# A scores block moved behind two transposes, and its exponential moved behind their copies

## The chip, the cores and the metric

One core of a Trainium2 chip runs the whole program. The metric is the device time of one execution in microseconds (us); for the kernel before it is the median of three runs.

## The reference

Four residual layers on `x` (64 batches of 128 tokens, width 128), with a context of 64 x 77 x 128:

```
x = x + xattn0(ctx, layernorm(x), mask)   # 8 heads of 64: queries from layernormed x,
                                          # keys and values from [layernormed ctx; x] (77 + 128 rows)
x = x + ffn0(layernorm(x))                # int8-quantised 128 x 128 product
x = x + xattn1(layernorm(x), ctx)         # scores = (x We) ctx^T, softmax over the tokens, times ctx, W2^T
x = x + ffn1(layernorm(x))                # 8 experts, 128 -> 512 -> 128, one per token by argmax
```

The change lies in `xattn0`. Its core, for one batch and each head:

```
q, k = l2norm(q) * q_scale, l2norm(k) * k_scale
attn = softmax(8 * q @ k^T + mask)        # 128 queries, 77 + 128 keys
out  = attn @ v;  y = layernorm(concat_heads(out) @ Wo)
```

## The kernel before

The first stage (to about 890 us) handles one batch per round, software-pipelined over batches. The function `latent_and_route` writes one instruction stream for each engine by hand; each stream is a function `run(j, par, rho, g, inside)` that is called for every round j, and semaphores order the engines among one another. `par` is j mod 2, `rho` is (j - 2) mod 4, and g numbers groups of four batches. In every round an engine does parts of several batches: for batch j the scores, for batch j - 1 the weighted sum and the output projection, for batch j + 1 the products that give q and k, for batch j + 2 the transposes of the normalised x and context. Between these, each group of four batches gets one step of the two middle layers, chosen by `rho`. Rounds 18 to 57 run in a hardware loop (`LOOP_FROM`, `LOOP_TURNS`), ten turns of four rounds (there `inside` is true, and waits are against values in registers); the rounds before and after are written out. After this stage come the tables that sort the tokens by expert, and a second program (from about 890 us) that runs the experts.

TensorE's order in a round j is: the transposes of q and k of batch j (L1044), a piece of the middle layers, the value products (L900 to L902), another piece, the q and k products of batch j + 1, another piece, the weighted sum of batch j - 1 (`weighted`, L1062, 64 matmuls on 64-column halves), `scores(0)` (L1092), the two transposes of `xc_hat` (L1111), the four transposes of `o_n` (L1117), `scores(1)` (L1092 again), and the output projection (L1131). `scores(kt)` makes 8 matmuls, recorded as 16, on 64 rows each, alternating between the upper and lower half of the array.

Which waits stand ahead of which of these blocks:

- `scores(0)` waits for the copies of q, k and v of this batch (`q_copied`, `k_copied`, `v_copied`).
- The transposes of `xc_hat` write bank 7 of PSUM. They wait in `seven_emptied` for whoever reads bank 7 for the middle layers in this round: for rho = 1 and a group in flight that is `vs_done`, the end of four ScalarE copies `v_s` (L422), which in turn wait for VectorE's `sinv` (L734). They also wait for `hat_ready` (written in the round before) and `o_cent`.
- The transposes of `o_n` wait for `on_done` (VectorE, L814).
- `scores(1)` waits for the first exponential (`exp_done`), since its last part overwrites bank 6, which the first exponential reads.
- The output projection waits for the copy of `o_t` on ScalarE (`ot_done`, L472) and for the copies of `xc_t` (`xct_sb`).

ScalarE's order in the same stretch is: `v_s` (only rho = 1), the Ln and Exp of the rsqrt (L453, L456), the first exponential (`exps((0,))`, L444), the two `xc_t` copies (L466) that wait for the transposes of `xc_hat`, the `o_t` copy (L472), and the exponentials 1, 3 and 2. GpSimd then splits `xc_t` into `xc_hi` and `xc_lo` (L574, L576), which the products two rounds on read. VectorE scales `qk_hat` for the next round's transposes (L821) and writes the next `xc_hat` (L828).

Of the kernel before, what the change touches and what calls it, by code (L numbers as in the profile page):

```python
# [46 lines left out]
def latent_and_route(nc, x_res, ctx_res, ident, w1_all, w2_all, table, sent, padded, sorted_rows, x, ctx, mask,  # L47
# [16 lines left out]
    with ExitStack() as stack:  # L64
# [3 lines left out]
        def sem(name):  # L68
            return stack.enter_context(nc.semaphore(name))
# [159 lines left out]
        q_copied = sem("q_copied")  # L229
        k_copied = sem("k_copied")  # L230
# [3 lines left out]
        v_copied = sem("v_copied")  # L234
# [43 lines left out]
        def has(b, inside):  # L278
            return inside or 0 <= b < B
# [81 lines left out]
        def _(act):  # L361
# [10 lines left out]
            def run(j, par, rho, g, inside=False):  # L372
# [67 lines left out]
                def exps(units):  # L440

                    for n in units:
                        act.wait_ge(sim_done, 4 * j + n + 1)
                        nc.scalar.activation(prob[:, n // 2, n % 2 * INNER:(n % 2 + 1) * INNER], ps_s[n], ACT.Exp,  # L444
                                             bias=(mask_now[:, par:par + 1] if n > 1 else
                                                   neg_shift[:, 0:1])).then_inc(exp_done, 1)

                if chained(j, inside):

                    act.wait_ge(var_ready, chain(j, inside))  # L450
                    if has(j + 1, inside):
# [3 lines left out]
                    act.wait_ge(ln_done, chain(j, inside))  # L455
                    nc.scalar.activation(rs_y0[:, :], rs_ln[:, :], ACT.Exp, scale=-0.5,  # L456
                                         bias=lift_bias[:, 0:1]).then_inc(y0_done, 1)
                if has(j, inside):
                    exps((0,))
                if has(j + 2, inside):  # L460

                    act.wait_ge(xcT_done, j + 3)
                    if has(j, inside):
                        act.wait_ge(lo_done, j + 1)
                    for n in (0, 1):
                        last = nc.scalar.activation(xc_t[:, par, n, :], ps_xc[:, n * P:(n + 1) * P], ACT.Identity,  # L466
                                                    scale=ln_cols[:, 2 * n:2 * n + 1], bias=ln_cols[:, 2 * n + 1:2 * n + 2])
                    last.then_inc(xct_sb, 1)
                if has(j - 1, inside):

                    act.wait_ge(onT_done, j)
                    nc.scalar.activation(o_t[:, :], ps_ot, ACT.Copy).then_inc(ot_done, 1)  # L472
                if has(j, inside):
                    exps((1, 3, 2))

            act.wait_ge(setup_g, FIRST_G)
            run(-3, 1, 3, -3)
            act.wait_ge(ld_ln, 4 * 16)
            run(-2, 0, 0, -2)

            act.wait_ge(setup_v, SETUP_V)
            rounds(run, act)
            fill_up(act, range(SP_FILLS, E))

# [412 lines left out]
        def _(pe):  # L897
# [131 lines left out]
            def seven_emptied(j, rho, g, inside):  # L1029

                if not inside and 0 <= j < E:
                    pe.wait_ge(s["w_copied"], 2 * j + 1)
                for at, name, of in ((0, "tb_copied", g - 1), (1, "vs_done", g - 1), (2, "ctx_copied", g),
                                     (3, "ke_copied", g)):
                    if rho == at and group(of, inside):
                        after(pe, name, of, inside)

            def run(j, par, rho, g, inside=False):
# [47 lines left out]
                def scores(kt):  # L1086

                    for t in range(PAIRS):
                        cols = slice(t * P, (t + 1) * P)
                        for half in (0, 1):  # L1090
                            rows = slice(half * DH, (half + 1) * DH)
                            last = nc.tensor.matmul(ps_s[2 * kt + half][:, cols], k_t[rows, kt, cols], q_t[rows, cols],  # L1092
                                                    start=True, stop=True)
                            if t == PAIRS - 1:
                                last.then_inc(sim_done, 1)

                if has(j, inside):

                    pe.wait_ge(q_copied, j + 1)
                    pe.wait_ge(k_copied, 2 * j + 2)  # L1100
                    pe.wait_ge(v_copied, 2 * j + 2)
                    scores(0)
                seven_emptied(j, rho, g, inside)
                if has(j + 2, inside):

                    pe.wait_ge(hat_ready, j + 3)

                    if has(j - 2, inside):
                        pe.wait_ge(o_cent, j - 1)
                    for n in (0, 1):  # L1110
                        last = nc.tensor.transpose(ps_xc[:, n * P:(n + 1) * P], xc_hat[:, par, n, :], ident[:, :])  # L1111
                    last.then_inc(xcT_done, 1)
                if has(j - 1, inside):

                    pe.wait_ge(on_done, j)
                    for t in range(PAIRS):
                        last = nc.tensor.transpose(ps_ot[:, t * P:(t + 1) * P], o_n[:, t * P:(t + 1) * P], ident[:, :])  # L1117
                    last.then_inc(onT_done, 1)
# [15 lines left out]

            pe.wait_ge(setup_g, FIRST_G)
            run(-3, 1, 3, -3)
            run(-2, 0, 0, -2)
            pe.wait_ge(setup_g, SETUP_G)
            pe.wait_ge(setup_v, 4)
            nc.tensor.transpose(ps[:, 6, 0:P], mask_f[:, :], ident[:, :]).then_inc(s_maskT, 1)  # L1140
            pe.wait_ge(setup_v, SETUP_V)
            rounds(run, pe)

            after(pe, "before_done", NG - 1, False)
# [300 lines left out]
```

## Time and profile before

| | |
|---|---|
| runs | 1102.37, 1104.26, 1106.83 us; median 1104.26 |
| the profiled execution | 1102.37 us; span from first to last instruction 1100.7 us |
| mean granted TensorE clock | 0.959 |
| busy over the span | TensorE matmul 995.1 us (90%), VectorE 790.4 (72%), ScalarE 746.4 (68%), GpSimd 501.2 (46%) |

Times in the rows are microseconds from the span's start. PE is TensorE's matmul stream and PEld its weight loads, which overlap it; DVE is VectorE, ACT is ScalarE, POOL is GpSimd. The ends of matmuls are modelled, their starts are recorded. A group in the timeline merges neighbours of one line; its second number reaches from the first start to the last end.

### The profile page before, as it was taken

The numbers are of one execution on the slowest core, as the hardware profiler recorded it, in microseconds if no ns is written. First come the engines' busy times: TensorE is split into PE (matmuls) and PEld (weight loads), VectorE is DVE, ScalarE is ACT, GpSimd is POOL, SyncE is SP. The second block draws the span as 40 slices with busy tenths as digits, with TensorE's granted clock in tenths as the row PEclk, the third lists the DMA queues.
The fourth block names the chain that finished last, engine by engine and source line by source line (L and its number), as shares of the span: only waits on it lengthen the run. The fifth ranks groups of instructions, "written<-read, shape, count | busy, mean of one in ns | idle before, by whom it ended". The sixth has DMA issues, their size and how long they took to land. (4 is left out here: it accounts for less than half of the span.)

```text
span 1100.7 us, 33620 instructions
## 1 busy us (share of the span) xinstructions
PE 995.1 (90%) x11005; PEld 868.2 (79%) x11006; DVE 790.4 (72%) x2551; ACT 746.4 (68%) x1758; POOL 501.2 (46%) x1166
## 2 busy tenths in 40 slices
PE   2899999999999999999999999999998534999995
PEld 1788888888888888888888888888887434888885
DVE  4566788888888888888888888888876533555553
ACT  2787787777787777777777778777775212566663
POOL 3342334443544444344544353544434532666665
PEclk9899999999999999999999999999999556999998
DMA  5632000000000000000000000000000002222000
GB/s 153 193 93 58 2 2 2 6 8 7 6 5 5 5 5 10 0 10 0 10 2 7 5 5 5 5 5 5 12 2 11 11 10 65 73 77 73 31 25 16
DMA packets 45277, 28.18 MB, mean 26 GB/s; under 512 B 11087, under 2 KB 41874, under 8 KB 45218
## 3 DMA queue, kind: packets, MB, share of 16 engines
q1 hardware_dynamic: 39298, 17.65, 6.1%
q0 software_dynamic: 4352, 8.50, 2.3%
q10 hardware_dynamic: 1568, 1.25, 0.4%
q8 instruction: 36, 0.59, 0.2%
q14 instruction: 23, 0.19, 0.1%
HBM read 17.82 MB, written 10.08 MB: 25 GB/s over the span
## 5 line engine op out<-in xcount | busy, mean ns | idle before, releaser
L801 DVE TENSOR_REDUCE sumsq<-qk_hat 128x8 f32<-128x512 f32 x192 | 126.1, 681 | 46.6 <-ACT qk_hat L405 46.1
L1092 PE MATMUL ps<-qT_all,kT_all 64*128 64x128 f32 x2048 | 148.7, 285 | 1.8 <-ACT w_all L412 1.2
L1062 PE MATMUL ps<-v_sb,prob 128*64 128x65 f32 x4096 | 144.1, 224 | 4.6 <-ACT qq_t L430 2.4
L1062 PEld LDWEIGHTS ps<-v_sb,prob 128*64 128x64 f32 x4096 | 128.9, 138 | 23.4 <-issue 13.2
L444 ACT ACTIVATE prob<-ps,neg_shift 128x512 f32<-128x512 f32 x128 | 88.7, 693 | 78.5 <-PE ps L1092 78.5
L821 DVE TENSOR_TENSOR qk_hat<-ps,rstd 128x512 f32<-128x512 f32 x192 | 120.6, 684 | 27.4 <-POOL rstd L567 25.8
L900 PE MATMUL ps<-w_hi,xc_hi 128*128 128x512 f32 x320 | 138.8, 434 | 0.8 <-DVE mask_bias L869 0.8
L1092 PEld LDWEIGHTS ps<-qT_all,kT_all 64*128 64x128 f32 x2048 | 124.2, 187 | 19.1 <-ACT prob L444 13.3
L405 ACT ACTIVATE qk_hat<-ps 128x512 f32<-128x512 f32 x192 | 113.3, 598 | 37.1 <-PE ps L902 26.8
L560 POOL TENSOR_TENSOR rs_t<-rs_y 128x32 f32<-128x32 f32 x73 | 17.6, 241 | 265.4 <-ACT rs_y L456 265.4
L902 PE MATMUL ps<-w_hi,xc_lo 128*128 128x512 f32 x320 | 127.1, 397 | 0.0
L901 PE MATMUL ps<-w_lo,xc_hi 128*128 128x512 f32 x320 | 126.2, 394 | 0.0
L1297 ACT ACTIVATE h_t<-ps,w_now 128x128 f32<-128x128 f32 x288 | 82.4, 369 | 49.8 <-PE ps L1366 49.8
L392 ACT ACTIVATE v_sb<-ps 128x512 f32<-128x512 f32 x128 | 76.6, 600 | 41.2 <-PE ps L902 35.4
L1044 PE MATMUL ps<-ident,qk_hat 128*128 128x128 f32 x768 | 95.8, 275 | 4.3 <-DVE qk_hat L821 4.3
L1044 PEld LDWEIGHTS ps<-ident,qk_hat 128*128 128x128 f32 x768 | 87.1, 142 | 4.8 <-DVE qk_hat L821 4.5
L524 POOL DMA_INDIRECT sorted_rows<-stage,idx x64 | 72.0, 1126 | 27.2 <-issue 15.3
L444 ACT ACTIVATE prob<-ps,mask_now 128x512 f32<-128x512 f32 x128 | 82.5, 714 | 0.3
L1366 PE MATMUL ps<-t_t,w_now 128*128 128x128 f32 x576 | 80.5, 284 | 0.0
L1317 POOL DMA_INDIRECT out_dram<-o_now,o_idx x72 | 71.5, 993 | 17.1 <-issue 17.1
L1374 PE MATMUL ps<-w_all,h_t 128*128 x576 | 77.0, 277 | 0.4 <-ACT h_t L1297 0.4
L1131 PE MATMUL ps<-wo_sb,o_t 128*128 128x128 f32 x512 | 75.0, 290 | 1.9 <-ACT o_t L472 0.7
(208 smaller groups left out, 2153.5 us busy)
## 6 DMA issues: line engine op xcount, KB each, us to landing
rows<-sorted_rows SPq DMA_DIRECT2D x72, 65.5 KB
w_all<-in_L_ffn_W_dram SPq DMA_DIRECT2D x16, 256.0 KB, 5.9
x_res<-in_x_dram SPq DMA_DIRECT2D x5, 768.0 KB
ctx_res<-in_ctx_dram SPq DMA_DIRECT2D x5, 462.0 KB
out_dram<-o_now,o_idx POOLq DMA_INDIRECT x72
sorted_rows<-stage,idx POOLq DMA_INDIRECT x64, 2.4
sorted_rows<-fill SPq DMA_DIRECT2D x1, 524.0 KB, 5.4
qk_hat<-in_L_xattn_Wkv_dram ACTq DMA_DIRECT2D x1, 512.0 KB, 4.8
```

Source lines behind the costliest of these rows:

```text
L405: nc.scalar.activation(sq[:, n * INNER:(n + 1) * INNER], ps_qk[:, n, :], ACT.Square).then_inc(sq_done, 1)
L444: nc.scalar.activation(prob[:, n // 2, n % 2 * INNER:(n % 2 + 1) * INNER], ps_s[n], ACT.Exp, bias=(mask_now[:, par:par + 1] if n > 1 else ...
L801: nc.vector.reduce_sum(sumsq[:, n * H:(n + 1) * H], sq[:, n * INNER:(n + 1) * INNER].rearrange("p (h d) -> p h d", d=DH), AX).then_inc(ss_ ...
L821: nc.vector.tensor_tensor(qk_hat[:, n * INNER:(n + 1) * INNER].rearrange("p (h d) -> p h d", d=DH), ps_qk[:, n, :].rearrange("p (h d) -> p ...
L900: nc.tensor.matmul(dst, tok_hi, w_hi[:, w:w + INNER], start=True, stop=False)
L901: nc.tensor.matmul(dst, tok_hi, w_lo[:, w:w + INNER], start=False, stop=False)
L902: return nc.tensor.matmul(dst, tok_lo, w_hi[:, w:w + INNER], start=False, stop=True)
L1044: last = nc.tensor.transpose(ps_qk[:, n, t * P:(t + 1) * P], qk_hat[:, n * INNER + t * P:n * INNER + (t + 1) * P], ident[:, :])
L1062: last = nc.tensor.matmul(dst[half:half + DH, :], prob[:, kt, at + half:at + half + DH], v_sb[:, 1 - par, kt, h, :], start=kt == 0, stop=k ...
L1092: last = nc.tensor.matmul(ps_s[2 * kt + half][:, cols], k_t[rows, kt, cols], q_t[rows, cols], start=True, stop=True)
L1297: last = nc.scalar.activation(h_t[:, par, c, :], ps_h[par][:, c * P:(c + 1) * P], ACT.Relu, bias=w1_now[:, par, F + c:F + c + 1])
L1366: last = nc.tensor.matmul(ps_h[par][:, c * P:(c + 1) * P], w1_now[:, par, c * P:(c + 1) * P], t_t[:, par, :], start=True, stop=True)
```

## The change

On TensorE the block `scores(0)` of batch j, with its three waits, moves from right behind the weighted sum to behind the transposes of `xc_hat` and their waits. On ScalarE the first exponential moves from ahead of the two `xc_t` copies to behind them. No instruction is added or removed, and `seven_emptied` stays where it was, so it now stands ahead of `scores(0)`.

```diff
--- before.py
+++ after.py
@@ -455,8 +455,6 @@
                     act.wait_ge(ln_done, chain(j, inside))
                     nc.scalar.activation(rs_y0[:, :], rs_ln[:, :], ACT.Exp, scale=-0.5,
                                          bias=lift_bias[:, 0:1]).then_inc(y0_done, 1)
-                if has(j, inside):
-                    exps((0,))
                 if has(j + 2, inside):
 
                     act.wait_ge(xcT_done, j + 3)
@@ -466,6 +464,8 @@
                         last = nc.scalar.activation(xc_t[:, par, n, :], ps_xc[:, n * P:(n + 1) * P], ACT.Identity,
                                                     scale=ln_cols[:, 2 * n:2 * n + 1], bias=ln_cols[:, 2 * n + 1:2 * n + 2])
                     last.then_inc(xct_sb, 1)
+                if has(j, inside):
+                    exps((0,))
                 if has(j - 1, inside):
 
                     act.wait_ge(onT_done, j)
@@ -1094,12 +1094,6 @@
                             if t == PAIRS - 1:
                                 last.then_inc(sim_done, 1)
 
-                if has(j, inside):
-
-                    pe.wait_ge(q_copied, j + 1)
-                    pe.wait_ge(k_copied, 2 * j + 2)
-                    pe.wait_ge(v_copied, 2 * j + 2)
-                    scores(0)
                 seven_emptied(j, rho, g, inside)
                 if has(j + 2, inside):
 
@@ -1110,6 +1104,12 @@
                     for n in (0, 1):
                         last = nc.tensor.transpose(ps_xc[:, n * P:(n + 1) * P], xc_hat[:, par, n, :], ident[:, :])
                     last.then_inc(xcT_done, 1)
+                if has(j, inside):
+
+                    pe.wait_ge(q_copied, j + 1)
+                    pe.wait_ge(k_copied, 2 * j + 2)
+                    pe.wait_ge(v_copied, 2 * j + 2)
+                    scores(0)
                 if has(j - 1, inside):
 
                     pe.wait_ge(on_done, j)
```

## Rows read from the trace of the kernel before

**Rows 1.** Busy us (x instructions) by stretch: PE, PEld, DVE, ACT, POOL; clock, DMA.
```profile
350.00:450.00 100.00, 99.14 (x1190) 85.91 (x1187) 83.67 (x270) 76.60 (x167) 46.02 (x117) 1.00 0.02 5
...
840.00:900.00 60.00, 30.51 (x205) 24.59 (x204) 29.66 (x126) 14.51 (x48) 28.04 (x57) 0.62 0.04 12
```

**Rows 2.** Waits of TensorE's weight loads, whole span: us, times, longest.
```profile
PEld ps L1092 <- ACT prob L444: 13.3, 64, 0.6
...
PEld ps L1131 <- ACT o_t L472: 11.3, 49, 0.9
```

**Rows 3.** Waits of all engines, 400 to 700 us: us, times, longest.
```profile
ACT prob L444 <- PE ps L1092: 28.6, 18, 1.8
```

**Rows 4.** Timeline of an ordinary round: start us, us, engine, line, operation [idle before].
```profile
515.59 2.32 PE L1062 MATMUL ps<-v_sb,prob 128*64 128x65 f32 x64
...
517.84 1.16 PE L1092 MATMUL ps<-qT_all,kT_all 64*128 64x128 f32 x16
...
518.20 0.69 DVE L814 TENSOR_TENSOR o_n<-ps,rden 128x512 f32<-128x512 f32 x1
...
518.81 1.88 DVE L821 TENSOR_TENSOR qk_hat<-ps,rstd 128x512 f32<-128x512 f32 x3
...
518.93 0.44 PE L1111 MATMUL ps<-ident,xc_hat 128*128 128x128 f32 x2
...
519.03 0.69 ACT L444 ACTIVATE prob<-ps,neg_shift 128x512 f32<-128x512 f32 x1 [1.80 <-PE ps L1092]
...
519.21 0.60 PE L1117 MATMUL ps<-ident,o_n 128*128 128x128 f32 x4
...
519.62 0.80 ACT L466 ACTIVATE xc_t<-ps,ln_cols 128x128 f32<-128x128 f32 x2
...
519.77 1.16 PE L1092 MATMUL ps<-qT_all,kT_all 64*128 64x128 f32 x16
...
520.30 0.60 ACT L472 ACTIVATE o_t<-ps 128x512 f32<-128x512 f32 x1
...
520.96 1.16 PE L1131 MATMUL ps<-wo_sb,o_t 128*128 128x128 f32 x8
...
521.85 1.34 PEld L1044 LDWEIGHTS ps<-ident,qk_hat 128*128 128x128 f32 x12
```

**Rows 5.** Timeline of a round with rho = 1 in the hardware loop.
```profile
528.57 2.09 PE L1062 MATMUL ps<-v_sb,prob 128*64 128x65 f32 x64
...
530.49 1.13 ACT L422 ACTIVATE v_s<-ps,sinv 77x128 f32<-77x128 f32 x4 [1.21 <-DVE sinv L734]
...
530.58 1.16 PE L1092 MATMUL ps<-qT_all,kT_all 64*128 64x128 f32 x16
...
531.86 0.41 PE L1111 MATMUL ps<-ident,xc_hat 128*128 128x128 f32 x2
...
532.85 1.16 PE L1092 MATMUL ps<-qT_all,kT_all 64*128 64x128 f32 x16
...
533.94 1.16 PE L1131 MATMUL ps<-wo_sb,o_t 128*128 128x128 f32 x8
```

**Rows 6.** Timeline of a round with rho = 1 ahead of the loop.
```profile
172.31 1.13 ACT L422 ACTIVATE v_s<-ps,sinv 77x128 f32<-77x128 f32 x4 [1.20 <-DVE sinv L734]
...
173.52 0.44 PE L1111 MATMUL ps<-ident,xc_hat 128*128 128x128 f32 x2
...
174.09 0.66 PE L1117 MATMUL ps<-ident,o_n 128*128 128x128 f32 x4
...
174.68 1.16 PE L1092 MATMUL ps<-qT_all,kT_all 64*128 64x128 f32 x16
```

**Rows 7.** Timeline of round j = 63.
```profile
835.01 1.13 ACT L422 ACTIVATE v_s<-ps,sinv 77x128 f32<-77x128 f32 x4 [0.30 <-DVE sinv L734]
...
835.85 1.16 PE L1092 MATMUL ps<-qT_all,kT_all 64*128 64x128 f32 x16
```

**Rows 8.** Timeline four rounds after the round of rows 5.
```profile
579.77 1.45 PE L1062 MATMUL ps<-v_sb,prob 128*64 128x65 f32 x42
```

## The prediction

> **What bounds the kernel now.** I read the busy time by stretch first [rows 1]. Between 350 and 450 us TensorE is busy 99.14 of 100 us at a granted clock of 1.00 (the 2.4 GHz level), VectorE 83.67 and ScalarE 76.60. The same four rounds repeat there, so the time of this stage is the length of TensorE's own instruction stream plus the short holes in it. Then I read who ends TensorE's holes [rows 2]. Its second scores group (L1092) is held by the first exponential (L444), 13.3 us in 64 times; its output projection (L1131) by the copy of o_t (L472), 11.3 us in 49 times. These are the only waits around the moved block, and 49 is a count that comes back below. Last I read single rounds in the timeline: an ordinary one [rows 4], one with rho = 1 in the hardware loop [rows 5], one with rho = 1 ahead of the loop [rows 6]. ScalarE waits for TensorE in each round [rows 3], so nothing carries over from one round to the next on ScalarE; I take a delay of TensorE as lasting.
>
> I call the blocks by letters: W is the weighted sum (L1062), S0 and S1 the two scores groups (L1092), X the two transposes of xc_hat (L1111), O the four transposes of o_n (L1117), F the output projection (L1131), E0 the first exponential. Before: W S0 X O S1 F. After: W X S0 O S1 F.
>
> **A rule for the seams, from rows.** S0, S1 and W work on parts of the array (64*128 and 128*64 in the rows), X, O and F on all of it. Where the shape changes, the next block begins 0.07 us ahead of the end that the profile gives the last: W ends at 515.59 + 2.32 = 517.91 and S0 begins at 517.84; S0 ends at 519.00 and X begins at 518.93 [rows 4]; O ends at 174.75 and S1 begins at 174.68 where nothing holds it [rows 6]. X and O have one shape: O begins 0.28 after X began [rows 4]. X alone, between two changes, thus costs 0.44 - 0.07 = 0.37.
>
> **The ordinary round.** X needs nothing of this round that is late: ScalarE had been idle for 1.80 us when E0 began at 519.03, so the copy that frees bank 7 was over by 517.23 [rows 4]; xc_hat was written in the round before. So X takes S0's place at 517.84 and S0 begins at 517.84 + 0.37 = 518.21. E0 begins 1.19 after S0 (519.03 - 517.84) and S1 0.74 after E0 (519.77 - 519.03) [rows 4]. E0 then begins at 519.40, if ScalarE is free. The two xc_t copies that now stand ahead of it take 0.80 and can start when X is done, some 0.45 after 517.84, so they are over near 519.1: nothing. S1 begins at 518.21 + 1.93 = 520.14, against 519.77: 0.37 later. On TensorE S1 could have begun earlier: O now starts 1.09 after S0, at 519.30, takes 0.66 as it does after a hole [rows 6], and lets S1 in at 519.89. So the cover that E0 had (X and O, 0.84 before) shrinks to O alone, and TensorE stands for 0.25 us more ahead of S1.
>
> Something comes back at F. Before, F began 1.19 after S1, held by o_t, which queued behind E0 and the xc_t copies. Unheld it begins 1.09 after S1 (533.94 - 532.85) [rows 5]. Now xc_t is out of the way, o_t starts when E0 ends, near 520.1, and is done by 520.7, ahead of 520.14 + 1.09 = 521.23. So F begins at 521.23 instead of 520.96: the round loses 0.37 - 0.10 = 0.27 us. The o_n product (518.20 + 0.69) is early enough for O in both.
>
> **The round with rho = 1.** Here X must also wait for vs_done, the four v_s copies of ScalarE, because they read bank 7. S0 never waited for them, and it ran while they did. Now W is followed by a wait with S0 queued behind it. In the loop W lets the next block in at 530.58, v_s ends at 530.49 + 1.13 = 531.62, and X begins 0.24 later at 531.86 [rows 5]. X begins there in both kernels, since v_s hangs on work of TensorE and of ScalarE further up in the round, which does not move. After: S0 at 531.86 + 0.41 - 0.07 = 532.20, S1 1.93 later at 534.13, against 532.85: 1.28 us later. F follows S1 after 1.09 in both. E0 is due at 533.39, 1.77 us after v_s ends, which is room for the Ln and Exp on 32 columns and the 0.80 of xc_t between them.
>
> Ahead of and behind the loop the same round has its wait end sooner: v_s ends at 172.31 + 1.13 = 173.44 and X begins at 173.52 [rows 6]. S0 would begin at 173.52 + 0.37 = 173.89 and S1 at 175.82, against 174.68: 1.14 us later.
>
> **The count.** X and S0 are in one round for j = 0 to 61: 62 rounds. The v_s wait is in those with rho = 1 from j = 11 on: 11, 15, 19 ... 59, which is 13, ten in the loop (19 to 55) and three outside. The other 49 are ordinary, the 49 of [rows 2]. For j = 62 nothing changes. For j = 63 there is no X, but the wait for v_s now stands ahead of S0: v_s ends at 836.14 and S0 began at 835.85 [rows 7]; with the 0.08 of [rows 6], S0 begins 0.37 later.
>
> Sum: 49 x 0.27 = 13.2; 10 x 1.28 = 12.8; 3 x 1.14 = 3.4; 0.4 for j = 63; together 29.8 us. Nothing else is added or taken away: same instructions, same DMAs; no DMA issue is moved. GpSimd gets xc_t some 1.2 us sooner in ordinary rounds and VectorE's second xc_hat may no longer run beside xc_lo, but neither is what TensorE waits for, so I count 0. The profiled execution took 1102.4 us, so the sum gives 1132.2. That execution is the lowest of the three runs and 1.9 us under their median (1104.26); I name 1133.
>
> **Bounds of what no row shows.** No row shows X right behind W. Below: if the two changes of shape around X cost nothing, X costs the two steps of the X-to-O seam, 0.28, instead of 0.37, and the 49 rounds lose 0.18 each: 4.4 us less, 1128. Above: S0's three waits might be paid in the open, as the waits ahead of X are in the loop, where they take 0.24 against 0.08 outside it [rows 5, 6]. 0.16 in each of the loop's 40 rounds is 6.4 us more, 1139. I take the seam of 0.07, since all four seams in [rows 4 to 6] that nothing holds have it.
>
> The Trainium skill, TensorEngine Tiling (Array Packing), Key Properties, says that a change of tiling mode drains TensorE, which speaks against this change, as it has four changes where there were three. The trace agrees that a change costs something; read as a full drain, the rule would have each block begin at the end of the last, 0.07 later for the one change more, 62 x 0.07 = 4.3 us and 1137.
>
> **The rivals.**
> Only one half shows (0.07). If v_s came earlier, or the ordinary rounds paid nothing, the time would be 1116 to 1120. Against it: v_s ends 1.0 us after S0's start in both, [rows 5, 6], and E0 is named ahead of S1 64 times [rows 2].
> Not slower (0.05). The place is the end of the round: if the next round's transposes (L1044) waited for qk_hat, TensorE's delay would vanish in that wait, and the 0.10 at F is not needed either; the time would be 1102. It decides where qk_hat ends later than TensorE comes: it ends at 518.81 + 1.88 = 520.69 and TensorE comes at 521.85 [rows 4], so VectorE would have to be 1.2 us later than it is. In the same way, were ScalarE the ring that sets the round, its o_t and second exponential coming 0.2 sooner in 49 rounds would save 10 us, 1092; its wait for TensorE's products [rows 3] speaks against it.
> Slower than forecast (0.08). If in the loop's 40 rounds the open waits cost 0.16 us twice, ahead of X and ahead of S0, it is 12.8 us more, 1145. TensorE's clock is the other way: it now stands 1.3 us at a stretch in 13 rounds, and the granted clock was 0.62 in the stretch where TensorE was half busy (840 to 900 us) [rows 1]. A round of 12.8 us at 1.2 GHz throughout would take up to 12.8 us more, so one such round in all gives 1145 and two give 1158. With some 97 of 100 us still busy I hold it for unlikely.
> The forecast has 0.80, with its own range 1127 to 1140.
>
> **How the numbers follow.** About 0.5% (5.5 us) is what a measurement of this kernel can tell from no change. Slower by more takes the forecast, the half and the slower case: 0.95. The not-slower rival gives 0.03 to same and 0.02 to faster. The range reaches down to the half case, the one nearest to the forecast (1117), and up to the upper bound with some room (1142).
>
> **What would show it.** Order W X S0 O S1 F on TensorE. In ordinary rounds S0 0.37 after X begins, S1 still held by E0 and for longer than 0.2, F no longer held by o_t: its wait should shrink to nearly nothing. In rho = 1 rounds a hole of 1.2 to 1.3 us ahead of X. Four rounds before, from W to W, took 51.2 us (528.57 to 579.77, [rows 5, 8]); now 51.20 + 3 x 0.27 + 1.28 = 53.29. The prediction fails if the hole at X is missing, if S0 does not follow X at once, or if the round's start gives the loss back.

## Result and the profile after

The changed kernel takes 1130.88 us (median of four runs, 1130.2 to 1132.98) against 1104.64 us before: the ratio is 1.0241, with a 95% interval of 1.0217 to 1.0266. The forecast was 1133, with 1127 to 1140 for the likeliest case and 1117 to 1142 as its whole range.

The stretch in which the rounds run, from the start of W in round 1 to the start of F in round 63, shows where the time went. First the kernel before, in three windows (columns: window, length, busy us with instruction counts of PE, PEld, DVE, ACT and POOL, granted clock, DMA share, GB/s):

```profile
0.00:48.60 48.60, 23.03 (x121) 18.32 (x122) 22.21 (x62) 20.42 (x43) 16.57 (x69) 0.93 0.61 177
48.60:838.90 790.30, 782.80 (x9434) 677.60 (x9433) 644.34 (x2042) 610.12 (x1306) 340.33 (x892) 1.00 0.04 11
838.90:1100.70 261.80, 189.23 (x1454) 172.31 (x1452) 123.81 (x448) 115.85 (x410) 144.33 (x206) 0.84 0.14 41
```

The same windows of the changed kernel:

```profile
0.00:47.90 47.90, 22.04 (x121) 17.54 (x122) 21.82 (x62) 20.36 (x43) 16.49 (x69) 0.96 0.63 182
47.90:867.70 819.80, 788.45 (x9434) 676.70 (x9433) 622.60 (x2042) 628.35 (x1306) 329.69 (x893) 1.00 0.04 11
867.70:1127.30 259.60, 185.57 (x1454) 168.62 (x1452) 123.73 (x448) 116.13 (x410) 144.30 (x205) 0.86 0.14 41
```

The rounds are 819.8 - 790.3 = 29.5 us longer. TensorE's busy time hardly grew (782.8 to 788.5), so most of it is standing. The two stretches outside these rounds were 2.9 us shorter in this execution, at a somewhat higher mean clock (0.96 against 0.93, and 0.86 against 0.84), although the change touches them only in round 0, which it makes 0.36 us longer (from the transposes at L913 to those at L1044: 4.86 before, 5.22 after).

An ordinary round after, which answers to [rows 4]:

```profile
531.77 2.32 PE L1062 MATMUL ps<-v_sb,prob 128*64 128x65 f32 x64
...
534.02 0.44 PE L1105 MATMUL ps<-ident,xc_hat 128*128 128x128 f32 x2
...
534.38 0.69 DVE L814 TENSOR_TENSOR o_n<-ps,rden 128x512 f32<-128x512 f32 x1
...
534.39 1.16 PE L1092 MATMUL ps<-qT_all,kT_all 64*128 64x128 f32 x16
534.58 0.81 ACT L464 ACTIVATE xc_t<-ps,ln_cols 128x128 f32<-128x128 f32 x2 [1.17 <-PE ps L1105]
...
535.48 0.66 PE L1117 MATMUL ps<-ident,o_n 128*128 128x128 f32 x4
535.58 0.69 ACT L444 ACTIVATE prob<-ps,neg_shift 128x512 f32<-128x512 f32 x1 [0.20 <-PE ps L1092]
...
536.18 0.60 ACT L472 ACTIVATE o_t<-ps 128x512 f32<-128x512 f32 x1
...
536.32 1.16 PE L1092 MATMUL ps<-qT_all,kT_all 64*128 64x128 f32 x16 [0.18 <-ACT prob L444]
...
537.41 1.16 PE L1131 MATMUL ps<-wo_sb,o_t 128*128 128x128 f32 x8
```

Read it downwards on PE: W ends at 534.09 and X begins at 534.02, so the seam of 0.07 holds for the pair that no row of before had. S0 begins 0.37 after X. O begins 1.09 after S0 and could let S1 in at 536.07 (535.48 + 0.66 - 0.07), but S1 begins at 536.32, 0.05 after E0's end at 536.27, so TensorE stands for 0.25. F follows after 1.09. From W's start, S1 comes at 4.55 (before: 4.18) and F at 5.64 (before: 5.37).

A round with rho = 1 after, which answers to [rows 5]:

```profile
545.03 2.09 PE L1062 MATMUL ps<-v_sb,prob 128*64 128x65 f32 x64
...
546.93 1.13 ACT L422 ACTIVATE v_s<-ps,sinv 77x128 f32<-77x128 f32 x4 [1.20 <-DVE sinv L734]
...
548.30 0.41 PE L1105 MATMUL ps<-ident,xc_hat 128*128 128x128 f32 x2 [1.19 <-ACT v_s L422]
...
548.64 1.16 PE L1092 MATMUL ps<-qT_all,kT_all 64*128 64x128 f32 x16
...
550.58 1.16 PE L1092 MATMUL ps<-qT_all,kT_all 64*128 64x128 f32 x16 [0.19 <-ACT prob L444]
...
551.67 1.16 PE L1131 MATMUL ps<-wo_sb,o_t 128*128 128x128 f32 x8
```

W would let X in at 547.05. v_s ends at 548.06 and X begins at 548.30: TensorE stands for 1.2 us, and S0 behind it. F comes 6.64 after W's start, where it came 5.37 before. Four rounds, from this W to the one at 598.30, take 53.27 us, and the forecast was 53.29.

Over the whole span, the waits of TensorE's weight loads (columns as in [rows 2]):

```profile
PEld ps L1092 <- ACT prob L444: 27.6, 64, 1.0
PEld ps L1105 <- issue: 25.1, 12, 11.9
...
PEld ps L1105 <- ACT v_s L422: 3.4, 3, 1.1
```

The weight loads of S1 now wait 27.6 us for E0, where it was 13.3. They wait in every round of both kernels; how long the matmul stream itself stands there is told by its own rows (busy us, mean ns of one, then the idle time ahead of it and what ended it), before and then after:

```profile
L1092 PE MATMUL ps<-qT_all,kT_all 64*128 64x128 f32 x2048 | 148.7, 285 | 1.8 <-ACT w_all L412 1.2 <-ACT prob L444 0.4
```

```profile
L1092 PE MATMUL ps<-qT_all,kT_all 64*128 64x128 f32 x2048 | 148.7, 285 | 12.7 <-ACT prob L444 12.4 <-ACT v_s L422 0.3
```

Ahead of S1 it stood 0.4 us before and stands 12.4 us now. The wait of F for o_t, 11.3 us in 49 times in [rows 2], has shrunk to one of 0.9 us, which belongs to the batch drained behind round 63 and was there before too. The hole ahead of X has two names: three rounds outside the loop name v_s (3.4 us), and in the loop, where the wait stands apart from the matmul that follows it, it goes as "issue". 11.9 us of that row is the start-up, as it was before.

### The profile page after: what moved, and what is told of

The parts are those of the page before. It is cut to its first block and busy times, and to the rows that moved or that the text cites. A ratio compares the mean times of both kernels' runs of the same rounds, so it can differ in the third digit from the quotient of the medians.

```text
span 1127.3 us, 33619 instructions
## 1 busy us (share of the span) xinstructions
PE 996.1 (88%) x11005; PEld 862.9 (77%) x11006; DVE 768.2 (68%) x2551; ACT 764.8 (68%) x1758; POOL 490.5 (44%) x1166
## 5 line engine op out<-in xcount | busy, mean ns | idle before, releaser
L1092 PE MATMUL ps<-qT_all,kT_all 64*128 64x128 f32 x2048 | 148.7, 285 | 12.7 <-ACT prob L444 12.4
L1092 PEld LDWEIGHTS ps<-qT_all,kT_all 64*128 64x128 f32 x2048 | 124.2, 187 | 38.4 <-ACT prob L444 27.6
L821 DVE TENSOR_TENSOR qk_hat<-ps,rstd 128x512 f32<-128x512 f32 x192 | 120.6, 684 | 26.8 <-POOL rstd L567 24.7
L1044 PE MATMUL ps<-ident,qk_hat 128*128 128x128 f32 x768 | 95.7, 275 | 4.1 <-DVE qk_hat L821 4.1
L1044 PEld LDWEIGHTS ps<-ident,qk_hat 128*128 128x128 f32 x768 | 87.0, 142 | 4.6 <-DVE qk_hat L821 4.5
L464 ACT ACTIVATE xc_t<-ps,ln_cols 128x128 f32<-128x128 f32 x128 | 51.6, 453 | 45.0 <-PE ps L1105 44.8
L524 POOL DMA_INDIRECT sorted_rows<-stage,idx x64 | 66.3, 1035 | 27.2 <-issue 15.3
```

The costliest lines, as they stand in the source:

```text
L821: nc.vector.tensor_tensor(qk_hat[:, n * INNER:(n + 1) * INNER].rearrange("p (h d) -> p h d", d=DH), ps_qk[:, n, :].rearrange("p (h d) -> p ...
L1044: last = nc.tensor.transpose(ps_qk[:, n, t * P:(t + 1) * P], qk_hat[:, n * INNER + t * P:n * INNER + (t + 1) * P], ident[:, :])
```

## Experiments

All are compared with the kernel before on the same chip. "In the rounds" is the stretch from W of round 1 to W of the drain behind round 63, measured in the timeline: 794.2 us before, 823.7 changed. There is one profile of each kernel, but the rounds repeat well: those that an edit leaves alone agree with the kernel before within 0.5 us in total.

### One part of the rounds at a time

The first kernel keeps the old order in the rounds with rho = 1 and has the new one elsewhere; the second is its complement.

```diff
-                if has(j, inside):
+                if has(j, inside) and rho == 1:

                     pe.wait_ge(q_copied, j + 1)
...
                     last.then_inc(xcT_done, 1)
+                if has(j, inside) and rho != 1:
+
+                    pe.wait_ge(q_copied, j + 1)
+                    pe.wait_ge(k_copied, 2 * j + 2)
+                    pe.wait_ge(v_copied, 2 * j + 2)
+                    scores(0)
```

This is TensorE's part against the kernel before; `exps((0,))` on ScalarE is split by the same conditions, and the complement has `==` and `!=` exchanged.

> The changed order everywhere but in the rounds with rho = 1, which keep the old order (S0 ahead of the wait for v_s and of X, E0 ahead of the xc_t copies). Theory (two separate losses: 0.27 us in ordinary rounds through E0's shorter cover, 1.28 us in rho = 1 rounds through the wait for v_s in front of S0): only the first is left, 47 rounds x 0.27 = 12.7 us, so 1104.6 + 12.7 = 1117.3. Rival (the whole loss is the wait for v_s): 1105. Rival (the reordering costs the same everywhere, 26.2 us / 62 rounds = 0.42 each): 1124.5.

> The complement: the old order everywhere but in the rounds with rho = 1. Theory: 10 x 1.28 + 3 x 1.14 + 0.4, and 2 x 0.27 for the two rho = 1 rounds without a group: 17.1 us, so 1121.7, and the losses of this kernel and of its complement add up to more than nine tenths of the whole. Rival (same cost in each round, 15 rounds x 0.42): 1111. Rival (only the wait counts): 1130.

Measured: 1117.3 us, ratio 1.0115 (1.0089 to 1.0142), and 1121.97 us, ratio 1.0153 (1.0135 to 1.0171), against 1104.78. In the rounds they lose 12.3 and 16.4 us, together 28.7 of the 29.5. The rounds are independent: each set keeps its own loss (12.4 and 16.9 us in the rounds that have the new order, 12.6 and 16.9 in the same rounds of the changed kernel), and the rivals with one price for every round, or with the wait alone, fall.

### One engine's half at a time

ScalarE's half alone (E0 behind the xc_t copies, TensorE as before):

```diff
-                if has(j, inside):
-                    exps((0,))
                 if has(j + 2, inside):
...
                     last.then_inc(xct_sb, 1)
+                if has(j, inside):
+                    exps((0,))
```

> ScalarE's half of the change alone: E0 behind the xc_t copies, TensorE in the old order. Theory: E0 now waits for X and for xc_t. X's end, 0.45 after its start at 518.93, lets xc_t in at 519.41, E0 0.68 later at 520.09 instead of 519.03; S1 follows E0 by 0.74 and F follows S1 by 1.09: F 0.96 later in 49 rounds, 0.87 in 13: 58 us, 1163. The cover of E0 is then what the ordinary rounds are about, and the change as made pays part of this. Rival (TensorE's order alone costs, through the added change of array shape and the wait for v_s; ScalarE has 30% of its time free): 1105 to 1110.

TensorE's half alone is the changed kernel with these ScalarE lines put back.

> TensorE's half alone: S0 behind X, but ScalarE still does E0 ahead of the xc_t copies. Theory: S0, E0 and S1 stand as in the changed kernel; what the changed ScalarE order gave back at F (o_t no longer behind xc_t) is taken away again. o_t begins 1.27 after E0 and takes 0.60, so F begins about 0.08 to 0.1 later than in the changed kernel in 62 rounds: 5 to 6 us, 1136. Rival (ScalarE's order is what costs): below 1110.

Measured: 1163.9 us, ratio 1.0539 (1.0509 to 1.057), and 1139.11 us, ratio 1.0308 (1.0283 to 1.0333). In the rounds ScalarE's half costs 58.7 us and TensorE's 35.3. In a timeline of ScalarE's half the chain is plain:

```profile
498.27 1.16 PE L1092 MATMUL ps<-qT_all,kT_all 64*128 64x128 f32 x16
...
499.36 0.44 PE L1111 MATMUL ps<-ident,xc_hat 128*128 128x128 f32 x2
...
499.92 0.81 ACT L464 ACTIVATE xc_t<-ps,ln_cols 128x128 f32<-128x128 f32 x2 [2.26 <-PE ps L1111]
500.62 0.68 ACT L444 ACTIVATE prob<-ps,neg_shift 128x512 f32<-128x512 f32 x1
...
501.35 1.16 PE L1092 MATMUL ps<-qT_all,kT_all 64*128 64x128 f32 x16 [1.12 <-ACT prob L444]
...
502.45 1.16 PE L1131 MATMUL ps<-wo_sb,o_t 128*128 128x128 f32 x8
```

E0 begins at 500.62, 2.35 after S0 instead of 1.19, because it stands behind xc_t, and xc_t behind X; S1 stands for 1.12 us. So the two halves of the change belong together. TensorE's half alone brings back the wait of F for o_t, by its waits:

```profile
PEld ps L1092 <- ACT prob L444: 27.6, 64, 1.0
...
PEld ps L1131 <- ACT o_t L472: 14.1, 62, 0.9
```

62 rounds x 0.09 to 0.10 is the 5.8 us that separates its rounds (829.5) from the changed kernel's. The medians lie 8.2 apart; the other 2.4 are not in the rounds, and no cause of them is shown.

### Does TensorE stand, or work, ahead of S1?

The same two transposes are added to O, once in the changed kernel and once in the kernel before. They repeat two of its four, so the result of O is the same.

```diff
-                    for t in range(PAIRS):
+                    for t in (0, 1, *range(PAIRS)):
                         last = nc.tensor.transpose(ps_ot[:, t * P:(t + 1) * P], o_n[:, t * P:(t + 1) * P], ident[:, :])
```

> The changed kernel with two more transposes (t = 0 and 1 a second time) at the head of O, between S0 and S1, in each round. Theory (behind O, TensorE stands for E0): O begins 0.84 ahead of S1 and would let it in after 0.59; two transposes more take 0.22 and fit into the 0.25 that is left, so nothing: 1131. Rival (TensorE's own work and its changes of array shape set the round, S1 is not held): 63 x 0.22 = 13.9 more, 1145.

> The same two transposes in the kernel before. Theory: there E0 is covered but for 0.035 us, so S1 moves by 0.22 - 0.035 = 0.18 in 49 rounds, of which the slack of F behind o_t (0.095) takes half: 49 x 0.09 + 15 x 0.22 = 7.7 us, 1112.4. Rival (E0 holds S1 before just as after): 1105; rival (nothing hides anything): 1119.

Measured: 1134.22 us, ratio 1.0259 (1.0239 to 1.0279), and 1113.4 us, ratio 1.0076 (1.006 to 1.0091), against 1105.01. The first median is 3.3 us above the changed kernel's, where nothing was expected. The windows of its profile tell where that lies:

```profile
0.00:50.50 50.50, 24.75 (x121) 19.95 (x122) 21.82 (x62) 20.71 (x43) 16.43 (x69) 0.90 0.60 174
50.50:870.20 819.70, 800.02 (x9560) 690.80 (x9559) 621.99 (x2042) 632.72 (x1306) 329.31 (x893) 1.00 0.04 11
870.20:1132.60 262.40, 187.04 (x1456) 170.16 (x1454) 123.84 (x448) 116.03 (x411) 143.73 (x205) 0.86 0.15 40
```

The rounds take 819.7 us, as without the transposes (819.8), while TensorE is busy 11.6 us more in them. The 5.3 us between the two spans (1132.6 and 1127.3) are all outside. The wait list of this kernel shows the exchange:

```profile
PEld ps L1092 <- ACT prob L444: 13.8, 64, 1.0
```

The wait fell by 13.8 us, which is the 0.22 of two transposes in each of some 62 rounds, and the matmul stream's own idle time ahead of S1 went from 12.4 us to 0.8:

```profile
L1092 PE MATMUL ps<-qT_all,kT_all 64*128 64x128 f32 x2048 | 149.5, 286 | 1.0 <-ACT prob L444 0.8 <-ACT v_s L422 0.3
```

So the standing was filled with work. In the kernel before, with E0 nearly covered, the same work costs 6.8 us in the rounds, where 7.7 were expected.

### The wait for v_s, without moving the order back

The changed kernel, with `sinv` computed ahead of the three sums instead of behind them; it needs nothing of them.

```diff
                 window(j, par, rho, g, inside)

+                if rho == 1 and group(g - 1, inside):
+                    after(dve, "pr_done", g - 1, inside)
+                    nc.vector.reciprocal(sinv[0:M, :], ssum[0:M, :]).then_inc(s["sinv_done"], 1)
...
-                if rho == 1 and group(g - 1, inside):
-
-                    after(dve, "pr_done", g - 1, inside)
-                    nc.vector.reciprocal(sinv[0:M, :], ssum[0:M, :]).then_inc(s["sinv_done"], 1)
```

> The changed kernel, with VectorE's sinv (L734) moved ahead of its three sumsq reductions, so that v_s is not late. Theory: v_s then ends about 530.4 instead of 531.6 on the clock of the shown round, ahead of W's end at 530.66, the hole in front of X is gone, and a rho = 1 round loses 0.27 like any other: 10 x 1.01 + 3 x 0.87 + 0.35 = 13.1 us less, 1117.8. Rival (the hole in front of X is the price of the three waits and the shape change, not v_s): 1131.

Measured: 1118.78 us, ratio 1.0118 (1.0102 to 1.0133). Timeline of a rho = 1 round:

```profile
435.20 2.09 PE L1062 MATMUL ps<-v_sb,prob 128*64 128x65 f32 x64
435.80 1.12 ACT L422 ACTIVATE v_s<-ps,sinv 77x128 f32<-77x128 f32 x4
...
437.22 0.44 PE L1105 MATMUL ps<-ident,xc_hat 128*128 128x128 f32 x2
...
437.59 1.16 PE L1092 MATMUL ps<-qT_all,kT_all 64*128 64x128 f32 x16
...
439.52 1.16 PE L1092 MATMUL ps<-qT_all,kT_all 64*128 64x128 f32 x16
...
440.61 1.16 PE L1131 MATMUL ps<-wo_sb,o_t 128*128 128x128 f32 x8
```

v_s ends at 436.92, ahead of W's end at 437.29, and X begins at 437.22 on the seam. The hole is gone with its cause, while order, waits and changes of array shape are the same. F comes 5.41 after W's start, only 0.04 behind the old order, and not the 0.27 that I had expected, because the old order lost time of its own in these rounds. There is a small hole ahead of X (531.86 in [rows 5], where S0 would have let X in at 531.67), and behind it O waits for o_n, which VectorE begins 0.85 after W's end in these rounds (531.51 in the kernel before) and 0.29 after it in [rows 4]. The weight loads of O in the kernel before, in the old order with early sinv (the first kernel of the next section), and in this kernel:

```profile
532.26 0.42 PEld L1117 LDWEIGHTS ps<-ident,o_n 128*128 128x128 f32 x4 [0.23 <-DVE o_n L814]
```

```profile
427.11 0.42 PEld L1117 LDWEIGHTS ps<-ident,o_n 128*128 128x128 f32 x4 [0.32 <-DVE o_n L814]
```

```profile
438.81 0.42 PEld L1117 LDWEIGHTS ps<-ident,o_n 128*128 128x128 f32 x4 [0.26 <-DVE o_n L814]
```

In the old order early sinv closes the hole ahead of X, but O then waits for o_n until 3.62 after W's start, and F comes at 5.30 instead of 5.37. In the changed order O comes at 3.62 as well, TensorE spends most of that time on S0, and E0 is what lets S1 in. So with early sinv the orders lie 0.11 apart in these rounds. In the rounds this kernel gains 15.2 us on the changed one, where 13.1 were expected. The medians, 1118.78 and 1130.88, lie only 12.1 apart: the time outside the rounds (the span less the stretch from W to W) was 309.5 us in this profile and 303.6 in the changed kernel's, and that scatter hides the miss.

### A version that beats both

The rounds showed one more kind of hole: in the middle of W TensorE waits for bank 3 to be emptied. ScalarE does the copy that empties it (qq_t, tc_t) behind one that is needed only at X (ctx_t, ke_t). In the kernel before, a round with rho = 2:

```profile
541.39 1.15 PE L1062 MATMUL ps<-v_sb,prob 128*64 128x65 f32 x32
541.75 0.42 ACT L428 ACTIVATE ctx_t<-ps 128x308 f32<-128x308 f32 x1
542.06 0.60 ACT L430 ACTIVATE qq_t<-ps 128x512 bf16<-128x512 bf16 x1
542.72 1.15 PE L1062 MATMUL ps<-v_sb,prob 128*64 128x65 f32 x32 [0.17 <-ACT qq_t L430]
```

Swapping each pair, with early sinv, in the order before:

```diff
+                    after(act, "qT_done", g, inside)
+                    nc.scalar.activation(qq_t[:, :, :], g_qt, ACT.Copy).then_inc(s["qt_copied"], 1)
                     after(act, "ctxT_done", g, inside)
                     nc.scalar.activation(ctx_t[:, :, :], g_seven[:, :, 0:M], ACT.Copy).then_inc(s["ctx_copied"], 1)
-                    after(act, "qT_done", g, inside)
-                    nc.scalar.activation(qq_t[:, :, :], g_qt, ACT.Copy).then_inc(s["qt_copied"], 1)
```

For rho = 3, tc_t goes ahead of ke_t in the same way. In the last of the three kernels below, VectorE's `place` (L718), which reads bank 3 in rounds with rho = 0, also goes ahead of its third sum.

> The kernel before with three moves that the study suggests: ScalarE does qq_t ahead of ctx_t and tc_t ahead of ke_t (bank 3 is waited for in the middle of W, bank 7 only behind S0), and sinv early. Theory: W takes 2.26 and 2.15 us from first to last matmul in rounds with rho = 2 and 3, against 1.86 unheld; both holes close: 14 x 0.39 + 13 x 0.29 = 9.2 us less, 1095.5; early sinv adds nothing here. Rival (the holes are the price of the waits in the stream, or the time is lost again at S1 and F, which are held by ScalarE): 1103 to 1105.

> The changed kernel with the three moves of the run before (qq_t ahead of ctx_t, tc_t ahead of ke_t, early sinv). Theory (the loss through E0's cover does not depend on the holes in W): 0.27 us in 49 rounds and some 0.1 in the 13 with rho = 1, over the 1095.4 of the old order with the same moves: 1110. Rival (a TensorE that runs ahead of ScalarE by 9 us has other waits, which hide the 0.27): 1097 to 1100.

> The kernel before with the three moves, and VectorE's place (L718) put ahead of its third sumsq reduction in rounds with rho = 0, so that the third hole in the middle of W (0.235 us, 13 to 14 rounds) closes as well. Theory: 3.1 us less than 1095.4, 1092.3; sumsq and with it the rsqrt chain end 0.2 later in these rounds, which the 1.2 us that qk_hat has to spare hides. Rival (the later rsqrt chain is what the next round waits for): 1095 to 1098.

Measured: 1095.36 us, ratio 0.991 (0.9897 to 0.9924), against 1105.01; the changed order with the same moves 1110.58 us, ratio 1.0064 (1.0044 to 1.0085); and with `place` moved up as well 1090.22 us, ratio 0.9886 (0.9866 to 0.9906), both against 1103.03. The first gains 8.8 us in the rounds: 8.0 in those with rho = 2 and 3, which the swaps touch, and 0.8 in those with rho = 1, which early sinv touches. The old order is the better one in the faster kernel too: in the rounds the pair takes 785.5 and 800.1 us, 14.6 apart. The last kernel takes 781.9 there, 3.6 less than the first, 3.0 of it with rho = 0. With rho = 3 and 0 its W runs through (L1068 is W here) in 2.09 us, like the unheld W of [rows 5]. First a round with rho = 3, where W took 2.37 us in the kernel before, then one with rho = 0, which answers to the 2.32 of [rows 4]:

```profile
446.98 2.09 PE L1068 MATMUL ps<-v_sb,prob 128*64 128x65 f32 x64
...
509.70 2.09 PE L1068 MATMUL ps<-v_sb,prob 128*64 128x65 f32 x64
```

What is left in it, by its waits (L1098 and L1137 are S1 and F here):

```profile
PEld ps L1098 <- ACT prob L444: 11.1, 51, 0.6
PEld ps L1137 <- ACT o_t L472: 11.1, 49, 0.9
```

## Why the prediction was right

- The seam. The pair W to X, the only price that no row showed, came out at 0.07, as taken. The two bounds set around it (no cost for the changes of shape, and S0's waits paid in the open) are both ruled out: S0 follows X by 0.37 in ordinary rounds. By the rule of the Trainium skill (TensorEngine Tiling (Array Packing), Key Properties) a change of mode drains TensorE; the trace agrees that a change costs (X takes 0.37 between two changes, and 0.28 ahead of O, which has its shape), and rules out the reading that the prediction priced at 4.3 us more, each block beginning at the profiled end of the last. As that end is modelled, whether the array empties stays open.
- The ordinary round. Forecast 0.27, made of 0.37 at S1 and 0.10 back at F. Measured 5.64 - 5.37 = 0.27, with S1 at +0.37. The transposes added to O show that the space ahead of S1 is standing and that 0.22 fits into it.
- The round with rho = 1 in the loop. Forecast 1.28, measured 6.64 - 5.37 = 1.27. Early sinv takes the hole away, so its cause is v_s.
- The count. Measured from W to W, the 48 ordinary rounds in the window lost 13.1 us, the ten with rho = 1 in the loop 12.65, the three outside it 3.3 and j = 63 0.4, together 29.5. Two readings behind it were not exact. The 49 waits of [rows 2] are 48 rounds and the drain; the 49th ordinary round is round 0, which has no W, O or F and lost 0.36, outside the window. And [rows 3] has 18 waits in a stretch of 24 rounds, so they do not show ScalarE waiting in each round; what shows that a delay of TensorE lasts is the way from F to the next W, which is the same in both kernels, within 0.02 us over all 63 rounds.
- Not slower, by a wait at the round's end or a ring through ScalarE: neither showed. The way from F to the next W did not shrink, and the losses of the two complementary sets of rounds add up.
- The clock did not fall: 1.00 over the rounds, with holes of 1.2 us in them.
- What the sum did not hold: the time outside the rounds. It counted 0 there, and this execution was 2.9 us shorter. The median moved by 26.2 us, 3.3 less than the 29.5 of the rounds. That the forecast of 1133 still lies within 2.1 us of the median is in part luck: the sum of 29.8 was added to the lowest execution of the kernel before, and added to its median of 1104.26 it would have given 1134.1. The time outside the rounds, the span less the stretch from W to W, scatters: the twelve profiles of this study, of kernels that hardly differ there, have 303.6 to 309.5 us of it, 306.5 in the kernel before and the least, 303.6, in the changed one. It goes with the clock: the three profiles with a mean granted clock of 0.965 or more have the shortest (303.6 to 305.4), the two with 0.957 are among the four longest (308.9 and 309.5), and the first stretch takes 48.6, 47.9 and 50.5 us at 0.93, 0.96 and 0.90 in the kernel before, the changed one and the changed one with two transposes more. All five executions of the changed kernel had 0.964 to 0.968, those of the kernel before 0.958 to 0.968 with a median of 0.960. So a scatter of some 6 us, larger than the 3.3, is shown; why the changed kernel's executions lie at its lower end is not.

## What to carry to other kernels

Before an instruction block moves past others, write down what covered each wait: here X and O covered the first exponential, and moving X away uncovered it. An engine that works in order pays a moved wait with everything queued behind it, so do not put a block that needs no wait behind one. And a copy that frees a bank should run in the order in which the banks are asked for: that was worth 8 us with no change of the work.

## What was not expected of the hardware

VectorE's second xc_hat (L828, from ctx_res) took 730 ns in the kernel before and 342 ns after, on the same shape; its group over 400 to 700 us, before and then after:

```profile
L828 DVE TENSOR_SCALAR xc_hat<-ctx_res,xc_stat,rstd 128x128 f32 x23 | 16.8, 730 | 0.0
```

```profile
L828 DVE TENSOR_SCALAR xc_hat<-ctx_res,xc_stat,rstd 128x128 f32 x23 | 7.9, 342 | 0.0
```

Before, it ran beside GpSimd's xc_lo; after, GpSimd has xc_t sooner and is done by then. The scaling of qk_hat (L821), which reads PSUM and runs beside xc_lo now, kept its 684 ns. The Trainium skill (SBUF — State Buffer, Who interferes with whom) says that a VectorE instruction in a two-port mode, which tensor_scalar can enter, and GpSimd lock each other out of a shared pair of ports, and that one with a single SBUF input outside these modes does not contend with GpSimd. The trace agrees with both, in 730 and 342 ns for L828 and 684 in either kernel for L821; the mode itself is not in it, and no run changes this overlap alone. It freed VectorE for some 22 us in the rounds (644.3 to 622.6 busy) and bought no time, since VectorE did not set the round.
